# Writing out every loop of a hand-scheduled GAT and expert-FFN kernel as straight code

## The chip, the core and the metric

The kernel runs on one core of a Trainium2 chip. A core has five engines that run their own instruction streams: TensorE (PE, with its weight loads as PEld), VectorE (DVE), ScalarE (ACT), GpSimd (POOL) and SyncE (SP, which issues most DMAs). The metric is the device time of one execution in microseconds (us); less is better.

## What is computed

The input x is 64 batches of 128 tokens with 128 features. A graph attention layer and a mixture-of-experts layer follow each other, each on a layer-normalised input and each added to it:

```python
x = x + gnn(layernorm(x), adj, W, a)
x = x + ffn(layernorm(x), Wr, br, W1, b1, W2, b2, gamma, beta)

def gnn(x, adj, W, a):                 # 4 heads of 32 features
    Wh = einsum('bnf,hfd->bhnd', x, W)
    e = leaky(ei[:, :, :, None] + ej[:, :, None, :])      # slope 0.2, masked by adj
    h = einsum('bhij,bhjd->bhid', softmax(e), Wh)
    return elu(h)

def ffn(x, ...):                       # 8 experts, 2 are chosen for each batch
    # routing from the mean over the batch's tokens; top 2, softmax of their weights
    h = gelu(x @ W1[e] + b1[e]);  y = h @ W2[e] + b2[e]
    return layernorm(sum_of_2(w * y) + x) * gamma + beta
```

The router looks at all batches before it chooses, so no batch can enter the expert layer before all have left the attention layer.

## The kernel before

The 64 batches are worked in 16 groups of 4 (`GROUPS`, `GRP`). All addresses and all waits are written by hand; each engine has its own program, and the engines meet at semaphores. Each stage is a step function of an engine, `step(n, q)`, in which n is the step and q = n % 2 chooses one of two buffers. A step works on group n and, further down its pipeline, on the groups before it. The helper `groups` runs a step function: the first `peel` steps are written out with n as a Python number, the steps up to `hi` run in a hardware loop (`eng.Fori`) that does two steps an iteration, with n as a register expression, and `drain` steps after them are written out again. The tests `isinstance(n, int)` in the steps are true only in written-out steps, and `due` and `wait` leave out what a written-out step doesn't need.

In a looped step, each address that depends on n and each wait for a count that depends on n is computed with register instructions on the engine. In addition `wait_apart`, in a looped step only, puts a subtraction and an addition on a register and two waits for `setup_done`, long satisfied, ahead of the wait proper. Quoted:

```python
def wait_apart(eng, s, n):
    if not isinstance(n, int):
        eng.reg_alu(counts[eng], n - 1, 1, ALU.add)
        n = counts[eng]
        eng.wait_ge(setup_done, 1)
        eng.wait_ge(setup_done, 1)
    wait(eng, s, n)
```

The stages, in the order of time:

- **A** (`a_step`): layer norm of x, its transposition, the projection by W. GpSimd computes 1/std (L338, L340) and a shift (L362, L365), VectorE the statistics (L514, L521) and half of the normalised values, ScalarE the other half and the copies out of PSUM, TensorE L928 and L936. SyncE meanwhile lays constants into the tiles `ROWS`, `LX` and `LM`, in one queue, and behind them sends the projected ej through DRAM (`ej_dram`, L281) into `ROWS` (L283) and into `LX` and `LM` (L287).
- **T** (`t_step`): for each batch, two matmuls (L965, L966) and a maximum over them on VectorE (L571). The first matmul waits for the first half of `ROWS<-ej_dram`, among others. GpSimd then makes the parts of `em_dram`.
- **X** (`x_step`): the attention. TensorE makes the scores (L1020, L1025, L1026), ScalarE a relu of them (L855), VectorE the sum `dif` (L619), ScalarE its exp `prb` (L860), TensorE the weighted sum (L985). For the group before: VectorE divides (L584, L588) and takes the minimum with 0 into `slot_b` (L643), ScalarE takes its exp (L865), VectorE makes the elu (L633), GpSimd adds it to X (L434), VectorE takes statistics (L514, L521), GpSimd 1/std and the normalised values `zs` (L338, L340, L345, L347), TensorE transposes them (L1001), and ScalarE keeps them (L875).
- **Routing**: straight code on all engines, and the expert biases through `mix_dram`.
- **F** (`f_step`): ScalarE fetches the two chosen experts' W1 for each batch (L893), TensorE multiplies (L1082), ScalarE takes the gelu (L909), TensorE multiplies by W2 (L1105). GpSimd prepares for group n the normalised input and the mixed bias in `slot_a` (L345, L347, L460) and x + beta (L465), then 1/std of group n-1 (L338, L340). VectorE in step n weights and adds for group n-1 (L727, L735), then for group n-2 subtracts the mean and multiplies by gamma (L754), takes statistics of n-1 (L743), finishes the output of n-2 (L765), and aggregates for n-1 (L748). GpSimd's L465 waits for L765 of the group two before it, L754 waits for L340, and TensorE's first L1105 of group g waits for L735 of group g-2.

GpSimd runs n = 2 to 15 of A, 6 to 15 of X and 4 to 15 of F in loops; VectorE n = 4 to 7 and 12 to 15 of A, most of T, and the same as GpSimd of X and F.

Of the kernel before, what the change touches and what calls it, by code (L numbers as in the profile page):

```python
# [47 lines left out]
def gat_moe_kernel(nc, x, adj, gat_w, gat_a, wr, br, w1, b1, w2, b2, gamma, beta,  # L48
# [13 lines left out]
    with ExitStack() as ctx:  # L62
# [138 lines left out]
        def groups(eng, step, lo, hi, peel, drain, between=None):  # L201

            for n in range(lo, lo + peel):
                step(n, n % 2)
            if between:
                between()
            with eng.Fori((lo + peel) // 2, hi // 2) as i:
                for q in range(2):  # L210
                    step(i * 2 + q, q)
            for n in range(hi, hi + drain):
                step(n, n % 2)

        def due(n, lo=0, hi=GROUPS):
# [37 lines left out]
        def _(sp):  # L253
# [69 lines left out]
            def store(n, q):  # L323
                wait(sp, f_o, GRP * (n + 1))
                sp.dma_start(out[bass.ds(n * GRP, GRP)].rearrange("b p f -> p b f"),
                             elu[:, q, :].rearrange("p (b f) -> p b f", f=P)).then_inc(stored[q], 16)

            groups(sp, store, 0, GROUPS, 2, 0)
            for q in range(2):
                sp.wait_ge(stored[q], 16 * GROUPS // 2)  # L330

        @block.gpsimd
        def _(pool):
# [21 lines left out]
            def a_step(n, q):  # L355
# [9 lines left out]
                nc.gpsimd.tensor_tensor(shift[:, q, 0:VA], zero[:, 0:VA], shift[:, q, 0:VA], ALU.subtract).then_inc(a_shift, 1)  # L365

            groups(pool, a_step, 0, GROUPS, 2, 0)

            linked = [0]
# [56 lines left out]
            def x_step(n, q):  # L426
# [9 lines left out]
                if due(g):  # L436
# [5 lines left out]
                    nc.gpsimd.tensor_copy(rstd2[:, at(g, GRP)], rstd[:, r, :]).then_inc(x_keep, 1)  # L442

            groups(pool, x_step, 0, GROUPS, 6, 5)

            def f_step(n, q):
# [709 lines left out]
```

## Time and profile before

| what | value |
|---|---|
| time, median of 3 runs | 366.92 us (366.4 to 367.94) |
| the profiled execution, first to last instruction | 364.4 us |
| TensorE busy | 296.8 us (81%) |
| VectorE busy | 294.5 us (81%) |
| ScalarE busy | 247.2 us (68%) |
| GpSimd busy | 217.3 us (60%) |
| mean granted TensorE clock | 0.936 of full |
| instruction queues of the DMA engines | 22 packets, 0.26 MB |

The median of the runs is 2.5 us above the profiled span, which leaves out what lies before the first and behind the last instruction. Busy shares are means over stages with different limits, so they say little of what a change is worth; the rows below are read by stage. In the timelines each line is one instruction or several alike in a row: start, duration, engine, line, operation, what it writes and reads, its shape, how many, and in brackets how long the engine was idle before it and what ended that. Where an operation's row shows no input shape, its address came from a register.

### The profile page before, as it was taken

The numbers are of one execution on the slowest core, as the hardware profiler recorded it, in microseconds if no ns is written. First come the engines' busy times: TensorE is split into PE (matmuls) and PEld (weight loads), VectorE is DVE, ScalarE is ACT, GpSimd is POOL, SyncE is SP. The second block draws the span as 40 slices with busy tenths as digits, with TensorE's granted clock in tenths as the row PEclk, the third lists the DMA queues.
The fourth block names the chain that finished last, engine by engine and source line by source line (L and its number), as shares of the span: only waits on it lengthen the run. The fifth ranks groups of instructions, "written<-read, shape, count | busy, mean of one in ns | idle before, by whom it ended". The sixth has DMA issues, their size and how long they took to land.

```text
span 364.4 us, 9318 instructions
## 1 busy us (share of the span) xinstructions
PE 296.8 (81%) x2146; PEld 240.0 (66%) x2147; DVE 294.5 (81%) x974; ACT 247.2 (68%) x746; POOL 217.3 (60%) x290
## 2 busy tenths in 40 slices
PE   0375879999999998899989743999999999999800
PEld 0364762312688776777767622999999999999800
DVE  6787749999679887888878974049999999999995
ACT  5388670000688788777887545799999999999400
POOL 7677541080726766567656850077777778777781
PEclk9999899999999999999999755799999999999965
DMA  7994420201010000000610000091111112011112
GB/s 221 290 426 102 53 49 3 43 2 43 0 41 6 1 3 0 0 0 0 208 39 0 1 0 3 27 405 63 32 33 29 29 29 57 29 29 29 32 54 58
DMA packets 22495, 22.48 MB, mean 62 GB/s; under 512 B 5983, under 2 KB 19895, under 8 KB 22071
## 3 DMA queue, kind: packets, MB, share of 16 engines
q1 hardware_dynamic: 22041, 21.83, 20.3%
q10 hardware_dynamic: 432, 0.39, 0.4%
q8 instruction: 9, 0.15, 0.2%
q14 instruction: 13, 0.11, 0.1%
HBM read 12.28 MB, written 4.82 MB: 47 GB/s over the span
## 4 chain that ended last, share of the span: by engine, by line
PE 56%; DVE 15%; issue 9%; ACT 8%; POOL 3%; DMA 2%; ACTq 1%; DVEq 1%; POOLq 1%; SPq 0%
PE PS L1082 17%; PE PS L1105 16%; PE PS L985 8%; PE PS L965 5%; ACT WH L875 3%; PE PS L966 3%; ACT prb L860 2%; DVE dif L619 2%; POOL rstd L340 2%; PE PS L1020 2%; DVE stats L514 2%; DVE slot_b L643 2%; PE PS L1026 2%; PE PS L1025 2%; DMA ROWS<-em_dram 2%
## 5 line engine op out<-in xcount | busy, mean ns | idle before, releaser
L985 PEld LDWEIGHTS PS<-WH,prb 128*128 128x128 f32 x512 | 65.9, 194 | 21.4 <-issue 12.9
L985 PE MATMUL PS<-WH,prb 128*128 (+1 forms) x512 | 66.4, 273 | 9.7 <-ACT prb L860 9.6
L1082 PE MATMUL PS<-WH,ROWS 128*128 (+1 forms) x512 | 70.4, 282 | 2.1 <-ACT ROWS L893 2.1
L1082 PEld LDWEIGHTS PS<-WH,ROWS 128*128 128x128 f32 x512 | 64.6, 198 | 2.6 <-issue 2.3
L619 DVE TENSOR_TENSOR dif<-lre,PS 128x512 f32<-128x512 f32 x64 | 43.7, 683 | 16.9 <-ACT lre L855 16.4
L855 ACT ACTIVATE lre<-PS 128x512 f32<-128x512 f32 x64 | 38.7, 605 | 24.9 <-PE PS L1020 22.2
L340 POOL TENSOR_TENSOR rstd<-rstd,neg_half 128x4 f32<-128x4 f32 x48 | 50.6, 1054 | 4.0
L893 ACT ACTIVATE ROWS<-LM 128x258 f32 x128 | 47.5, 434 | 0.9 <-issue 0.8
L754 DVE SCALAR_TENSOR_TENSOR dif<-slot_b,mv,gammab 128x128 f32<-128x128 f32 x64 | 40.3, 688 | 5.0 <-POOL rstd L340 5.0
L860 ACT ACTIVATE prb<-dif 128x512 f32<-128x512 f32 x64 | 40.8, 637 | 2.0 <-DVE dif L619 1.9
L571 DVE TENSOR_REDUCE mx<-PS 128x512 f32 (+1 forms) x64 | 38.4, 678 | 3.5 <-PE PS L966 3.5
L909 ACT ACTIVATE prb<-PS,ROWS 128x128 f32<-128x128 f32 x128 | 36.7, 372 | 5.2 <-ACT ROWS L893 3.0
L909 ACT ACTIVATE hexp<-PS,ROWS 128x128 f32<-128x128 f32 x128 | 36.7, 372 | 2.4 <-PE PS L1082 2.1
L460 POOL TENSOR_TENSOR slot_a<-slot_a,ROWS 128x512 f32<-128x512 f32 x16 | 20.5, 1279 | 26.5 <-DMA ROWS<-mix_dram 22.9
L338 POOL TENSOR_SCALAR rstd<-mv 128x4 f32<-128x4 f32 x48 | 11.6, 241 | 38.4 <-DVE mv L521 31.4
L1105 PE MATMUL PS<-ROWS,prb 128*128 x256 | 33.9, 275 | 0.0
L1105 PE MATMUL PS<-ROWS,hexp 128*128 x256 | 33.6, 275 | 0.0
L1105 PEld LDWEIGHTS PS<-ROWS,prb 128*128 128x128 f32 x256 | 31.1, 192 | 0.2 <-issue 0.2
L1105 PEld LDWEIGHTS PS<-ROWS,hexp 128*128 128x128 f32 x256 | 31.1, 192 | 0.0
L465 POOL TENSOR_TENSOR lre<-X,betab 128x512 f32<-128x512 f32 x16 | 20.4, 1276 | 17.8 <-DVE elu L765 17.8
L928 PE MATMUL PS<-ident,slot_a 128*128 128x128 f32 x64 | 11.6, 310 | 21.5 <-DVE slot_a L532 17.6
L514 DVE BATCH_NORM_STATS2 stats<-X 128x6 f32 (+1 forms) x128 | 27.7, 276 | 0.1
(140 smaller groups left out, 591.5 us busy)
## 6 DMA issues: line engine op xcount, KB each, us to landing
out<-elu SPq DMA_DIRECT2D x16, 256.0 KB, 2.3
ROWS<-mix_dram SPq DMA_DIRECT2D x1, 3072.0 KB, 13.2
LX<-ROWS SPq DMA_DIRECT2D x1, 2048.0 KB, 15.9
LM<-ROWS SPq DMA_DIRECT2D x1, 2048.0 KB, 13.5
LM<-in_L_ffn_W SPq DMA_DIRECT2D x1, 1024.0 KB
ROWS<-in_L_ffn_W SPq DMA_DIRECT2D x2, 512.0 KB
ROWS<-mix_dram SPq DMA_DIRECT2D x2, 512.0 KB, 4.5
ROWS<-prb SPq DMA_DIRECT2D x1, 768.0 KB
```

Source lines behind the costliest of these rows:

```text
L340: nc.gpsimd.tensor_tensor(rstd[:, q, :], rstd[:, q, :], neg_half[:, :], ALU.pow).then_inc(done, 1)
L514: nc.vector.bn_stats(stats[:, q, 6 * k:6 * k + 6], batches(X, n * GRP + k, 1)).then_inc(done, 1)
L571: nc.vector.tensor_reduce(mx[:, at(b, HEADS)], PS[:, k, :].rearrange("p (h j) -> p h j", j=P), AX.X, ALU.max).then_inc(t_mx, 1)
L619: nc.vector.tensor_tensor(dif[:, k % 2, :], lre[:, k % 2, :], PS[:, 2 + k % 2, :], ALU.add).then_inc(x_d, 1)
L754: nc.vector.scalar_tensor_tensor(dif[:, q, k * P:k * P + P], slot_b[:, q, k * P:k * P + P], mv[:, q, 2 * k:2 * k + 1], gammab[:, :], ALU.s ...
L855: nc.scalar.activation(lre[:, k % 2, :], PS[:, k % 2, :], ACT.Relu, scale=1 / ALPHA - 1).then_inc(x_l, 1)
L860: nc.scalar.activation(prb[:, (k + 1) % 2, :], dif[:, (k + 1) % 2, :], ACT.Exp, scale=ALPHA).then_inc(x_p, 1)
L893: nc.scalar.activation(w1s[:, q, k, j, :], W1T[:, bass.ds(e * SLOTW, SLOTW)], ACT.Identity).then_inc(f_w, 1)
L909: nc.scalar.activation(hid(k)[:, m * P:m * P + P], PS[:, k, m * P:m * P + P], ACT.Gelu, bias=w1s[:, q, k, j, FF + c:FF + c + 1]).then_inc( ...
L985: last = nc.tensor.matmul(PS[:, bank, o:o + AVW], prb[:, k % 2, h * P:h * P + P], v, start=True, stop=True)
L1082: last = nc.tensor.matmul(PS[:, k, m * P:m * P + P], w1s[:, q, k, j, c * P:c * P + P], zt, start=True, stop=True)
L1105: last = nc.tensor.matmul(o, hid(kk)[:, m * P:m * P + P], W2T[:, bass.ds(e * FC * P + f * P, P)], start=f == 0, stop=f == FC - 1)
```

## The change

`groups` no longer makes a loop. All steps from `lo` to `hi + drain` are written out, with n a Python number, and `between` keeps its place ahead of step `lo + peel`. So all addresses and all counts in waits are constants, the branch and the register instructions are gone, `wait_apart` is `wait` everywhere, and every `isinstance(n, int)` is true. The addresses of expert weights still come from registers, since they depend on the data.

```diff
-            for n in range(lo, lo + peel):
-                step(n, n % 2)
-            if between:
-                between()
-            with eng.Fori((lo + peel) // 2, hi // 2) as i:
-                for q in range(2):
-                    step(i * 2 + q, q)
-            for n in range(hi, hi + drain):
+            for n in range(lo, hi + drain):
+                if between and n == lo + peel:
+                    between()
                 step(n, n % 2)
```

In F one thing moves with it: GpSimd's step 4 waits for the third part of `mix_dram` itself (`n == g`), as well as step 3.

## Rows read from the trace of the kernel before

**Rows 1.** The chain that ended last, 338 to 364 us: start, us, what
```profile
342.22 1.79 PE PS L1105 x16
```

**Rows 2.** GpSimd's timeline in F: start, us, line, op, tiles, [idle before]
```profile
253.29 1.28 POOL L465 TENSOR_TENSOR lre<-X,betab 128x512 f32<-128x512 f32 x1 [2.05 <-DVE elu L765]
...
256.98 1.04 POOL L347 TENSOR_TENSOR slot_a<-slot_a,rstd 128x512 f32<-128x512 f32 x1
258.10 1.27 POOL L460 TENSOR_TENSOR slot_a<-slot_a,ROWS 128x512 f32<-128x512 f32 x1
261.75 1.28 POOL L465 TENSOR_TENSOR lre<-X,betab 128x512 f32<-128x512 f32 x1 [2.38 <-DVE elu L765]
...
274.52 1.27 POOL L460 TENSOR_TENSOR slot_a<-slot_a,ROWS 128x512 f32<-128x512 f32 x1 [0.27 <-POOL slot_a L347]
276.91 1.28 POOL L465 TENSOR_TENSOR lre<-X,betab 128x512 f32<-128x512 f32 x1 [1.11 <-DVE elu L765]
...
352.66 1.27 POOL L465 TENSOR_TENSOR lre<-X,betab 128x512 f32<-128x512 f32 x1 [1.11 <-DVE elu L765]
```

**Rows 3.** VectorE's timeline in F
```profile
255.92 3.86 DVE L754 SCALAR_TENSOR_TENSOR dif<-slot_b,mv,gammab 128x128 f32<-128x128 f32 x4 [0.25 <-POOL rstd L340]
...
272.07 2.59 DVE L754 SCALAR_TENSOR_TENSOR dif<-slot_b,mv,gammab 128x128 f32<-128x128 f32 x4 [0.34 <-POOL rstd L340]
...
338.80 1.12 DVE L735 SCALAR_TENSOR_TENSOR slot_b<-PS,wtok,zs 128x128 f32<-128x128 f32 x4
```

**Rows 4.** TensorE's timeline in F
```profile
340.25 1.08 PE L1105 MATMUL PS<-ROWS,prb 128*128 x8
```

**Rows 5.** VectorE's timeline, 258.18 to 259.4 alone
```profile
258.09 1.43 DVE L754 SCALAR_TENSOR_TENSOR dif<-slot_b,mv,gammab 128x128 f32<-128x128 f32 x1
```

**Rows 6.** ScalarE's timeline in X, 116 to 146 and 202 to 206
```profile
121.68 0.27 ACT L875 ACTIVATE WH<-PS 128x128 f32<-128x128 f32 x1
...
128.69 0.27 ACT L875 ACTIVATE WH<-PS 128x128 f32<-128x128 f32 x1
...
135.69 0.63 ACT L865 ACTIVATE hexp<-slot_b 128x512 f32<-128x512 f32 x1 [0.33 <-DVE slot_b L643]
...
203.43 0.26 ACT L875 ACTIVATE WH<-PS 128x128 f32 x1
```

**Rows 7.** VectorE's timeline in X
```profile
127.52 0.43 DVE L643 TENSOR_SCALAR slot_b<-slot_a 128x512 f32<-128x512 f32 x1
...
134.94 0.63 DVE L643 TENSOR_SCALAR slot_b<-slot_a 128x512 f32<-128x512 f32 x1
```

**Rows 8.** GpSimd's timeline in X
```profile
134.01 1.28 POOL L434 TENSOR_TENSOR X<-X,elu 128x512 f32 x1 [0.40 <-DVE elu L633]
```

**Rows 9.** The chain that ended last, 15 to 54 us
```profile
26.68 1.04 POOL rstd L340
...
29.09 1.04 POOL rstd L340
...
31.19 1.04 POOL rstd L340
```

**Rows 10.** SyncE's timeline, 8 to 93 us
```profile
48.40 0.28 SPq L283 DMA_DIRECT2D ROWS<-ej_dram  x1
```

**Rows 11.** The chain that ended last, 83 to 92 us
```profile
86.17 5.51 DMA ROWS<-em_dram
```

**Rows 12.** The reductions of L571: ns min/median/max, first and last start
```profile
L571 DVE TENSOR_REDUCE mx<-PS x64: 677/677/692, 54.1 to 91.8; 128x512 f32 x48, 128x4 f32<-128x512 f32 x16
```

**Rows 13.** TensorE's timeline, 47 to 55 us
```profile
53.50 0.38 PE L965 MATMUL PS<-mask,identb 128*128 128x512 bf16 x1 [0.43 <-ACT WH L827]
...
53.93 0.38 PE L965 MATMUL PS<-mask,identb 128*128 128x512 bf16 x1
```

**Rows 14.** Stretches: busy us of PE, PEld, DVE, ACT, POOL; clock; DMA; GB/s
```profile
33.30:36.30 3.00, 0.28 (x3) 0.08 (x1) 1.99 (x11) 2.40 (x7) 2.53 (x6) 1.00 0.65 82
37.72:41.13 3.41, 3.41 (x18) 3.29 (x17) 2.94 (x16) 2.31 (x6) 0.97 (x2) 0.50 0.56 71
```

## The prediction

> **What bounds the kernel now.** I read the views in this order: the chain that ended last, to see which engine closes each stage; the timelines of GpSimd and VectorE in a stretch that is already straight code and in one that is a loop, beside each other; ScalarE's timeline in the attention stage in the same way; then SyncE's queue and the clock around the start of the maximum stage. The kernel itself holds the experiment: `groups` writes the first steps of each loop out and loops over the rest, so for every step the trace shows one form beside the other.
>
> The stages, by the loops of the kernel: A (`a_step`, to about 53.5 us), T (`t_step`, to 92.4), X (`x_step`, to about 217), the routing, and F (`f_step`, 225 to the end). The last matmuls of F end at 344.0 [rows 1], yet the span is 364.4: the last 20 us are VectorE and GpSimd working off groups that TensorE delivered long ago. So F is set by a ring between those two, not by TensorE. In the loop GpSimd's L465 starts at 261.75 (n = 3) and 352.66 (n = 15), twelve steps in 90.91 us, 7.576 each [rows 2], while TensorE needs 7.15 a step: sixteen matmuls in 1.79 [rows 1], and 64 in a step. TensorE can't run much further ahead: before group g it waits for VectorE's L735 of group g-2; the last such wait ended at 339.92 and the matmuls began at 340.25 [rows 3, 4].
>
> **F, step by step.** The ring is: L465 (n), L338 and L340 (n-1), VectorE's four L754, four L743, four L765, then L465 (n+1). Inside it GpSimd also runs L345, L347 and L460 for group n. L754 reads two SBUF tensors, and no L754 finishes while one of these three runs. In the loop each of the three is preceded by register work (the row shows 0.27 us idle ahead of L460), and one L754 slips into the gap between L345 and L347, another between L347 and L460: the four take 2.59 us [rows 2, 3]. In the written-out step n = 3 there is no register work: L347 (256.98, 1.04 long) ends at 258.02 and L460 starts at 258.10. The L754 that started at 258.09 lost that race and took 1.43, until L460 was done; the four took 3.86 [rows 2, 3, 5]. So the straight step, L465 at 253.29 to L465 at 261.75, both engines in straight code, takes 8.46 us [rows 2]. The instruction overhead which the change removes is here what lets VectorE in.
>
> The change makes all twelve intervals from L465 of n = 3 like that: 12 x (8.46 - 7.576) = +10.6 us. In n = 4 an additional wait for the third part of `mix_dram` now stands between L347 and L460 (in the loop it was taken a step earlier); it widens one gap, for which I take off 0.3: +10.3. Everything else in F lies beside the ring: ScalarE's and TensorE's steps of 7.15 fit into 8.46, and TensorE will be held by the L735 of g-2. The tail after L465 of n = 15 is written out already and stays. Bounds: if one more L754 slips through in each step, the step is some 0.26 shorter (the pitch of L735, four in 1.12 [rows 3]): +7.4; if it is 0.1 longer: +11.8.
>
> **X.** The chain here goes through ScalarE: exp of the attention, L865, L875, L855, L860, TensorE. L865 waits for VectorE's L643 by 0.33 us in the loop, and in straight code it doesn't wait [rows 6]. L643 takes 0.63 in the loop and 0.43 in straight code [rows 7], since GpSimd's L434, which it can't overlap, starts late behind register work (0.40 idle [rows 8]); VectorE's own register work adds the rest. The written-out steps n = 4 and n = 5 start L875 at 121.68 and 128.69: 7.01. From n = 5 to n = 15 it is ten steps in 74.74, 7.474 each [rows 6]. All straight: 10 x (7.01 - 7.474) = -4.6 us. The wait that is latest then is L865 behind L860 and TensorE's L1020, which no loop overhead touches. Bounds: -5.2 (another 0.06 a step) and -3.5 (a quarter of it not had). Nothing downstream of X waits for a transfer of its own timing: the loads of the expert weights are issued by SyncE's wait in X and move with it.
>
> **A and T.** A's loop steps take 2.41 and 2.10 alternately, the longer ones with the branch [rows 9]; over its thirteen looped steps at 2.0 to 2.1, A would end 2 to 4 us earlier. None of it is had. T starts at 53.50 because its first matmul needs `ROWS<-ej_dram`, which SyncE issued at 48.40, last in a queue of constant transfers that no engine's loop delays [rows 10]. That row shows no landing; the same kind of transfer of `em_dram` took 5.51 from issue to the last wait [rows 11], which puts this one at about 53.5. T's 64 reductions come every 0.60 us, looped or not (54.1 to 91.8 [rows 12]): 0. What is new: TensorE, idle for 0.43 us before T now [rows 13], will be idle for 2.4 to 4.4. When it was idle for most of 33.3 to 36.3, the granted clock read 0.50 (1.2 GHz) from 37.72 to 41.13 [rows 14]. T's pair of matmuls comes every 0.43 at full clock [rows 13], so every 0.86 at half clock, longer than the 0.60 of VectorE. Four batches of that are +1.1 us; nothing gives it back. Bounds: 0 (the clock holds) and +2.1 (eight batches). I take +1.1.
>
> **Routing.** Straight already. Where the clock rises again after the router may move with the shift of X: 0, bounds -1 and +1. Code loading: straight code is longer. I take 0, since the written-out step of F shows no idle time that a wait doesn't explain [rows 2, 3].
>
> **Sum**: +10.3 - 4.6 + 1.1 = +6.8 us on a span of 364.4 gives 371.2. The median of the runs is 366.92, 2.5 above the span, so 373.7 us. A measurement of this kernel can tell about 0.5% from no change, 1.8 us.
>
> **A rule weighed.** The rows show that L754 and GpSimd's tensor operations exclude each other, and that with a gap of 0.08 GpSimd wins [rows 2, 5]. The Trainium skill, "SBUF — State Buffer", section "Who interferes with whom", says the ports that both use are an exclusive lock, for a VectorE instruction with two SBUF inputs against a GpSimd instruction that reads SBUF, and that whichever starts first holds it for its whole instruction. By its letter the L754 at 258.09 should have beaten the L460 at 258.10, and the first rival below would be the result, 358.9. The trace shows the opposite of that letter, though by 0.01 us only, which is why the rival has a chance.
>
> **The rivals.** (1) Faster: VectorE wins the short gaps. Then the ring closes as in the loop, where L465 follows 1.12 behind L460's end (275.79 to 276.91); in straight code L460 ends 6.08 after L465 (253.29 to 259.37), so the step is 7.20 [rows 2]: 12 x (7.20 - 7.576) = -4.5, and 366.9 - 4.5 - 4.6 + 1.1 = 358.9. It decides at one point: who follows at L347's end. For it: in the loop a gap of 0.27 lets one in. Against: the written-out step. (2) Mixed: half of the steps slip. +2.7 - 4.6 + 1.1, so 366 to 368, about the same. (3) Slower still: the straight code has to be loaded, and loads hold an engine, or TensorE, now held in each F step, drops to half clock; from 379 up. Against: the written-out steps show neither; TensorE would still be busy for 7.15 of 8.46.
>
> **How the numbers follow.** Forecast 0.74, rival 1 0.12, rival 2 0.07, rival 3 0.07. The forecast's own range: from +7.4 - 5.2 + 0 - 1 = +1.2 to +11.8 - 3.5 + 2.1 + 1 = +11.4, 368.1 to 378.3. Rival 2 is taken in below: 367.0 to 378.3, which leaves out rivals 1 and 3. Faster by over 0.5% is rival 1 and a little of 2: 0.14. Same: 0.08. Slower: 0.78.
>
> **What would show it.** L465's starts in F 8.4 to 8.5 apart from the first to the last, the four L754 together at 3.8 to 3.9, gaps of 0.08 between L345, L347 and L460, idle time of TensorE in F that VectorE's L735 ends; in X L875 every 7.0 us and no wait of L865 for L643; T's start still at 53.5 and half clock for some us behind it. The prediction is wrong if an L754 gets in between L347 and L460 in most steps, if X's step stays above 7.3, or if A's end moves T's start.

## The result, and the profile after

The median after is 373.85 us (four runs, 373.46 to 374.15) against 366.99 before on the same chip: a ratio of 1.0189, with a 95% interval of 1.0171 to 1.0207. 373.7 was forecast. The profiled span went from 364.4 to 371.5 us. In the kernel after, every line from L209 on has a number lower by 5: L465 is now L460, L460 is L455, L754 is L749, and so on.

**F.** GpSimd's timeline of the kernel after, the rows that answer to [rows 2]; n = 3, n = 4, a step in the middle, and n = 15:

```profile
259.25 1.28 POOL L460 TENSOR_TENSOR lre<-X,betab 128x512 f32<-128x512 f32 x1 [2.38 <-DVE elu L760]
...
267.57 1.28 POOL L460 TENSOR_TENSOR lre<-X,betab 128x512 f32<-128x512 f32 x1 [2.05 <-DVE elu L760]
...
284.35 1.27 POOL L460 TENSOR_TENSOR lre<-X,betab 128x512 f32<-128x512 f32 x1 [2.31 <-DVE elu L760]
...
286.91 1.04 POOL L340 TENSOR_TENSOR slot_a<-X,mv 128x512 f32<-128x512 f32 x1
288.03 1.04 POOL L342 TENSOR_TENSOR slot_a<-slot_a,rstd 128x512 f32<-128x512 f32 x1
289.15 1.27 POOL L455 TENSOR_TENSOR slot_a<-slot_a,ROWS 128x512 f32<-128x512 f32 x1
292.74 1.29 POOL L460 TENSOR_TENSOR lre<-X,betab 128x512 f32<-128x512 f32 x1 [2.32 <-DVE elu L760]
...
359.86 1.26 POOL L460 TENSOR_TENSOR lre<-X,betab 128x512 f32<-128x512 f32 x1 [2.31 <-DVE elu L760]
```

Subtract starts: 259.25 to 359.86 is twelve steps in 100.61 us, 8.38 each, where the loop took 7.576. L340 ends at 287.95, L342 at 289.07: both gaps are 0.08. Only the step from n = 3 to n = 4 took 8.32. There L342 ends at 263.98 and L455 starts 0.14 later, since one more wait stands between them, and one L749 got in:

```profile
262.94 1.04 POOL L342 TENSOR_TENSOR slot_a<-slot_a,rstd 128x512 f32<-128x512 f32 x1
264.12 1.40 POOL L455 TENSOR_TENSOR slot_a<-slot_a,ROWS 128x512 f32<-128x512 f32 x1
```

Next VectorE's timeline of the same step, which answers to [rows 3], and then the third L749 alone (as [rows 5]):

```profile
286.97 3.86 DVE L749 SCALAR_TENSOR_TENSOR dif<-slot_b,mv,gammab 128x128 f32<-128x128 f32 x4 [0.23 <-POOL rstd L335]
290.75 0.86 DVE L738 BATCH_NORM_STATS2 stats<-slot_b 128x6 f32<-128x128 f32 x4
291.54 1.12 DVE L760 SCALAR_TENSOR_TENSOR elu<-dif,rstd,lre 128x128 f32<-128x128 f32 x4
```

```profile
289.14 1.43 DVE L749 SCALAR_TENSOR_TENSOR dif<-slot_b,mv,gammab 128x128 f32<-128x128 f32 x1
```

One L749 completes with the end of each GpSimd operation and none in a gap; the one from 289.14 waits out L455, which began 0.01 us later in the record. And TensorE's waits from 240 to 352 us:

```profile
PE PS L1100 <- DVE slot_b L730: 6.1, 7, 1.0
```

TensorE is held by VectorE now, seven times by up to 1.0 us.

**X.** ScalarE's timeline, which answers to [rows 6], VectorE's L638, which answers to [rows 7], and ScalarE's L860 in the same step (the old L865 of [rows 6]):

```profile
130.90 0.27 ACT L870 ACTIVATE WH<-PS 128x128 f32<-128x128 f32 x1
...
200.99 0.27 ACT L870 ACTIVATE WH<-PS 128x128 f32<-128x128 f32 x1
```

```profile
171.79 0.43 DVE L638 TENSOR_SCALAR slot_b<-slot_a 128x512 f32<-128x512 f32 x1
```

```profile
172.43 0.62 ACT L860 ACTIVATE hexp<-slot_b 128x512 f32<-128x512 f32 x1
```

n = 5 to n = 15 took 70.09 us, 7.01 each, against 74.74. In the middle of X, L638 has the short duration. L860 has no idle time ahead of it, and from n = 5 to 15 ScalarE no longer waits for L638 at all.

**A's end and T's start.** TensorE's timeline (compare [rows 13]), the reductions (compare [rows 12]), and the stretch at half clock (compare [rows 14]; columns as there). Of L566 the three durations are the least, the median and the longest:

```profile
47.16 2.22 PE L931 MATMUL PS<-wx,slot_b 128*128 128x136 f32 x16
54.20 0.58 PE L960 MATMUL PS<-mask,identb 128*128 128x512 bf16 x1 [4.82 <-DMA ROWS<-ej_dram]
...
55.01 0.63 PE L960 MATMUL PS<-mask,identb 128*128 128x512 bf16 x1
...
55.86 0.63 PE L960 MATMUL PS<-mask,identb 128*128 128x512 bf16 x1
```

```profile
L566 DVE TENSOR_REDUCE mx<-PS x64: 680/680/693, 55.2 to 94.2; 128x4 f32<-128x512 f32 x64
```

```profile
52.44:59.27 6.83, 5.07 (x12) 1.75 (x13) 3.37 (x5) 0.00 (x0) 0.00 (x0) 0.50 0.13 26
```

TensorE is idle for 4.82 us ahead of T, from 49.38 to 54.20. From 52.44 to 59.27, 6.83 us, its granted clock is 1.2 GHz, and there the pairs come every 0.85 us. The transfer it waits for was also issued later. SyncE's timeline, which answers to [rows 10]:

```profile
48.95 0.28 SPq L278 DMA_DIRECT2D ROWS<-ej_dram  x1
```

**The account of the change** (by the profiled spans, 7.2 us before their rounding to 364.4 and 371.5):

| stretch | before | after | change |
|---|---|---|---|
| last reduction of T starts | 91.81 | 94.17 | +2.36 |
| from there to the first L870 of n = 4 in X (121.68, 123.89) | 29.87 | 29.72 | -0.15 |
| n = 4 to 15 of X | 81.75 | 77.10 | -4.65 |
| routing and start of F, to GpSimd's x + beta of n = 3 | 58.32 | 58.26 | -0.06 |
| n = 3 to 15 of F | 90.91 | 100.61 | +9.70 |
| tail | 11.7 | 11.7 | 0.0 |

### The profile page after: what moved, and what is told of

The parts are those of the page before. It is cut to its first block, busy times and chain, and to the rows that moved or that the text cites. A ratio compares the mean times of both kernels' runs of the same rounds, so it can differ in the third digit from the quotient of the medians.

```text
span 371.5 us, 7486 instructions
## 1 busy us (share of the span) xinstructions
PE 299.2 (81%) x2146; PEld 239.4 (64%) x2146; DVE 304.8 (82%) x974; ACT 245.3 (66%) x745; POOL 216.7 (58%) x290
## 3 DMA queue, kind: packets, MB, share of 16 engines
HBM read 12.28 MB, written 4.82 MB: 46 GB/s over the span
## 4 chain that ended last, share of the span: by engine, by line
PE 31%; DVE 23%; ACT 10%; POOL 9%; issue 9%; SPq 8%; DMA 8%; ACTq 0%; POOLq 0%; DVEq 0%
DVE dif L749 11%; PE PS L980 9%; PE PS L960 5%; POOL lre L460 4%; POOL rstd L335 4%; DVE elu L760 4%; SPq L270 4%; DMA LM<-ROWS 4%; PE PS L1077 3%; ACT WH L870 3%; PE PS L961 3%; ACT prb L855 3%; DVE stats L738 3%; PE PS L1015 2%; SPq L255 2%
## 5 line engine op out<-in xcount | busy, mean ns | idle before, releaser
L980 PEld LDWEIGHTS PS<-WH,prb 128*128 128x128 f32 x512 | 65.0, 191 | 16.7 <-ACT prb L855 11.3
L1077 PE MATMUL PS<-WH,ROWS 128*128 128x128 f32 x512 | 70.6, 283 | 2.1 <-ACT ROWS L888 2.1
L980 PE MATMUL PS<-WH,prb 128*128 128x64 f32 x512 | 65.6, 271 | 5.0 <-ACT prb L855 4.9
L749 DVE SCALAR_TENSOR_TENSOR dif<-slot_b,mv,gammab 128x128 f32<-128x128 f32 x64 | 55.5, 925 | 3.9 <-POOL rstd L335 3.9
L566 DVE TENSOR_REDUCE mx<-PS 128x4 f32<-128x512 f32 x64 | 38.8, 682 | 8.8 <-PE PS L961 8.7
L1100 PE MATMUL PS<-ROWS,prb 128*128 x256 | 34.7, 278 | 6.1 <-DVE slot_b L730 6.1
L460 POOL TENSOR_TENSOR lre<-X,betab 128x512 f32<-128x512 f32 x16 | 20.4, 1274 | 31.9 <-DVE elu L760 31.9
L455 POOL TENSOR_TENSOR slot_a<-slot_a,ROWS 128x512 f32<-128x512 f32 x16 | 20.6, 1286 | 24.4 <-DMA ROWS<-mix_dram 23.1
L960 PE MATMUL PS<-mask,identb 128*128 128x512 bf16 x64 | 26.2, 410 | 4.9 <-DMA ROWS<-ej_dram 4.8
L509 DVE BATCH_NORM_STATS2 stats<-X 128x6 f32<-128x128 f32 x128 | 27.6, 277 | 0.0
```

What stands on the lines that cost most here:

```text
L566: nc.vector.tensor_reduce(mx[:, at(b, HEADS)], PS[:, k, :].rearrange("p (h j) -> p h j", j=P), AX.X, ALU.max).then_inc(t_mx, 1)
L749: nc.vector.scalar_tensor_tensor(dif[:, q, k * P:k * P + P], slot_b[:, q, k * P:k * P + P], mv[:, q, 2 * k:2 * k + 1], gammab[:, :], ALU.s ...
L960: nc.tensor.matmul(PS[:, k, :], identb[:, :], mask4[:, :], start=True, stop=False)
L980: last = nc.tensor.matmul(PS[:, bank, o:o + AVW], prb[:, k % 2, h * P:h * P + P], v, start=True, stop=True)
L1077: last = nc.tensor.matmul(PS[:, k, m * P:m * P + P], w1s[:, q, k, j, c * P:c * P + P], zt, start=True, stop=True)
L1100: last = nc.tensor.matmul(o, hid(kk)[:, m * P:m * P + P], W2T[:, bass.ds(e * FC * P + f * P, P)], start=f == 0, stop=f == FC - 1)
```

## The experiments

Ratios are against the kernel before on the same chip, with 95% intervals; "step of F" is the distance between GpSimd's starts of x + beta.

### Which part does what

**`x_only`**: the kernel before with only `x_step` written out, on all engines. **`pool_f_only`**: the kernel before with only GpSimd's `f_step` written out. Both use this edit of `groups`, with another condition:

```diff
+        def written_out(eng, step):
+            return step.__name__ == 'x_step'     # pool_f_only: 'f_step' and eng is nc.gpsimd
         def groups(eng, step, lo, hi, peel, drain, between=None):
+            if written_out(eng, step):
+                for n in range(lo, hi + drain):
+                    if between and n == lo + peel:
+                        between()
+                    step(n, n % 2)
+                return
```

> The kernel before, with the loops of the attention stage X alone written out, on all engines. My theory: X gives 4.65 us (L875 every 7.01 us from n = 5 to 15 in place of 7.47), and neither F nor T moves: 362.3 us. The rival that the straight code of X costs its gain back, or that the gain comes from fewer instructions everywhere and not from this chain: 365 to 367.

> The kernel before, with GpSimd's loop of F alone written out; VectorE keeps its loop. My theory: all of F's loss comes from GpSimd's closed gaps, so the step of F is 8.4 us and the time 376 to 377 us. The rival that VectorE's own straight code takes part (it comes to L754 earlier or later against GpSimd): a step well below 8.2, 367 to 374 us. The rival that loading of straight code costs it: nothing of size here, about 367.

Measured: `x_only` 364.16 us, 0.9904 (0.9875 to 0.9933); its step of X is 7.01 (129.54 to 199.62), its step of F 7.58. `pool_f_only` 377.66 us, 1.0275 (1.0248 to 1.0301); its step of F is 8.38 (261.89 to 362.44), with VectorE still looped. X gains and F loses, and one engine's loop is enough for the whole loss. `x_only` was expected at 362.3 and came out 1.9 us above it. In its trace the span is 2.0 us shorter, where the steps of X gave 4.7: X began 0.85 us later than before (L875's counterpart of n = 4 at 122.53), 0.55 of which lies in T, whose first reduction started at 54.68; and 1.8 us were lost between X and F ("The small write" below).

**`all_but_pool_f`**: everything written out except GpSimd's `f_step`, with the same helper, `not (step.__name__ == 'f_step' and eng is nc.gpsimd)`.

> All loops written out but GpSimd's of F. My theory: the loss of F is gone, the gain of X stays, and so does the slow start of T: F's step 7.5 to 7.58 us, 363.5 us. The rival that VectorE's or TensorE's straight code in F costs something of its own: above 366.

Measured: 363.47 us, 0.9889 (0.9851 to 0.9928). GpSimd's timeline:

```profile
285.67 1.06 POOL L356 TENSOR_TENSOR slot_a<-slot_a,rstd 128x512 f32<-128x512 f32 x1 [0.25 <-POOL slot_a L354]
287.00 1.27 POOL L469 TENSOR_TENSOR slot_a<-slot_a,ROWS 128x512 f32<-128x512 f32 x1 [0.27 <-POOL slot_a L356]
289.38 1.27 POOL L474 TENSOR_TENSOR lre<-X,betab 128x512 f32<-128x512 f32 x1 [1.12 <-DVE elu L774]
```

The gaps of 0.25 and 0.27 are back, and the step of F is 7.58 with straight code on the four other engines. So the loss hangs on GpSimd's instruction stream alone.

### Is it the gap?

**`gap1`, `gap2`, `gap4`**: the kernel after, with one, two or four waits that are long satisfied ahead of L342 and L455 in F. Nothing else is changed; the loop had two such waits in `wait_apart`, beside its register work.

```diff
                 nc.gpsimd.tensor_tensor(... ALU.subtract).then_inc(done, 1)
+                for _ in range(2 if done is f_z else 0):
+                    pool.wait_ge(setup_done, 1)
                 wait_apart(pool, done, 2 * n + 1)
...
+                    for _ in range(2):
+                        pool.wait_ge(setup_done, 1)
                     wait_apart(pool, f_z, 2 * (n + 1))
```

> The changed kernel, with two waits for a semaphore that has long been set put ahead of L342 (the old L347) and of L455 (the old L460) in F on GpSimd: more instructions, no other work. My theory: the gap of 0.08 becomes about 0.2, one L749 gets into each, F's step falls from 8.39 to 7.4 to 7.6, and the time to 362 to 365 us. The rival that straight code is slower in F for another reason (loading, TensorE's waits): no gain, 374 us.

> As the kernel with two waits ahead of each of the two GpSimd instructions, but with one. My theory: what counts is whether the gap is long enough for the waiting L754 of VectorE to get in; the single additional wait of step n = 4 in the changed kernel made a gap of 0.14 us, and one got in there. So one wait does it too: F's step 7.35 to 7.5 us, 362 us. The rival that the gain grows with the length of the gap: a step between 7.5 and 8.3.

> With four waits ahead of each of the two. My theory: one L754 gets in as with two, and the longer gaps lie on the ring: F's step 7.6 to 7.7 us, 364 to 365 us. The rival that a longer gap lets more of VectorE in and shortens the step: below 7.4, under 361 us.

Measured: `gap2` 362.27 us, 0.9845 (0.9809 to 0.9882); `gap1` 362.36 us, 0.9852 (0.9825 to 0.9879); `gap4` 361.36 us, 0.9831 (0.98 to 0.9861). The step of F is 7.47 in all three (one of the twelve in `gap2` is 7.67). GpSimd's timeline of `gap2`:

```profile
285.00 1.04 POOL L340 TENSOR_TENSOR slot_a<-X,mv 128x512 f32<-128x512 f32 x1
286.21 1.14 POOL L344 TENSOR_TENSOR slot_a<-slot_a,rstd 128x512 f32<-128x512 f32 x1 [0.17 <-POOL slot_a L340]
287.52 1.37 POOL L459 TENSOR_TENSOR slot_a<-slot_a,ROWS 128x512 f32<-128x512 f32 x1 [0.17 <-POOL slot_a L344]
289.91 1.27 POOL L464 TENSOR_TENSOR lre<-X,betab 128x512 f32<-128x512 f32 x1 [1.02 <-DVE elu L764]
```

and VectorE's, the four together, then the second of them alone:

```profile
285.06 2.70 DVE L753 SCALAR_TENSOR_TENSOR dif<-slot_b,mv,gammab 128x128 f32<-128x128 f32 x4 [0.24 <-POOL rstd L335]
287.69 0.86 DVE L742 BATCH_NORM_STATS2 stats<-slot_b 128x6 f32<-128x128 f32 x4
288.47 1.36 DVE L764 SCALAR_TENSOR_TENSOR elu<-dif,rstd,lre 128x128 f32<-128x128 f32 x4
```

```profile
286.12 0.34 DVE L753 SCALAR_TENSOR_TENSOR dif<-slot_b,mv,gammab 128x128 f32<-128x128 f32 x1
```

The second one takes 0.34 at L340's end instead of 1.20, another does the same at L344's end, and it is GpSimd that is held: L344 takes 1.14 instead of 1.04, L459 1.37 instead of 1.27. The four L753 take 2.70 instead of 3.86, the four L764 1.36 instead of 1.12, since the first of these now meets L459: -1.16 + 0.24 = -0.92, the step's 8.38 to 7.47. One wait makes the gaps 0.14 and does the same; GpSimd's timeline of `gap1`:

```profile
289.84 1.04 POOL L340 TENSOR_TENSOR slot_a<-X,mv 128x512 f32<-128x512 f32 x1
291.03 1.17 POOL L344 TENSOR_TENSOR slot_a<-slot_a,rstd 128x512 f32<-128x512 f32 x1
292.34 1.40 POOL L459 TENSOR_TENSOR slot_a<-slot_a,ROWS 128x512 f32<-128x512 f32 x1
```

The point that decides lies between a gap of 0.08 and one of 0.14. One thing stays open: every gap into which an L749 or its counterpart got held one instruction more than a gap of 0.08, a wait or register work. No run made the gap longer without one, so that its length counts, and not the wait itself, is the likely reading and not a shown one. `gap4` missed its expectation: its gaps are 0.17, as with two waits, so the third and fourth wait cost no time, and the run is a second look at `gap2`'s F and tells nothing of wider gaps.

**`swap`**: the kernel after, with VectorE's statistics of the next group (L738) ahead of L749, so that fewer of them meet GpSimd.

```diff
-                    if due(g - 1):
-                        scaled()
                     if due(g):
                         measure(0, GRP)
                     if due(g - 1):
+                        scaled()
+                    if due(g - 1):
                         outputs()
```

> The changed kernel, with VectorE's order in F changed: its four L743, which read one tile, ahead of its four L754, which wait for GpSimd; no gap is added. My theory of the ring: the last of the four L754 still ends about 0.4 us behind the end of L460, but the 0.78 us of L743 no longer lie between it and L765. F's step falls from 8.39 to 7.6 us and the time to 364.5 us. The rival that the order of VectorE's work is not on the ring: no change, 373.8.

Measured: 365.61 us, 0.9952 (0.9931 to 0.9973). GpSimd's and then VectorE's timeline:

```profile
288.29 1.27 POOL L455 TENSOR_TENSOR slot_a<-slot_a,ROWS 128x512 f32<-128x512 f32 x1
291.23 1.27 POOL L460 TENSOR_TENSOR lre<-X,betab 128x512 f32<-128x512 f32 x1 [1.67 <-DVE elu L760]
```

```profile
285.89 0.87 DVE L738 BATCH_NORM_STATS2 stats<-slot_b 128x6 f32<-128x128 f32 x4
286.69 3.29 DVE L749 SCALAR_TENSOR_TENSOR dif<-slot_b,mv,gammab 128x128 f32<-128x128 f32 x4
290.01 1.14 DVE L760 SCALAR_TENSOR_TENSOR elu<-dif,rstd,lre 128x128 f32<-128x128 f32 x4
```

L738 runs beside GpSimd's L340 at its usual 0.87, and the step of F is 7.74, though the gaps are still 0.08. The order on the ring matters, as expected; a step of 7.6 and 364.5 us were expected, so the gain was 0.14 a step too small.

### The clock ahead of T

**`warm`**: the kernel after, with 20 matmuls on constants, whose result nobody reads, before the wait that starts T. **`gap2_warm`**: both edits.

```diff
+                if isinstance(n, int) and n == 0:
+                    for _ in range(20):
+                        nc.tensor.matmul(PS[:, 6, :], identb[:, :], mask4[:, :], start=True, stop=True)
                 if isinstance(n, int) and n % HG == 0:
                     pe.wait_ge(ej_rows[n // HG], 16)
```

> The changed kernel, with 20 matmuls whose result nobody reads, into a bank that is free then, ahead of TensorE's wait for ROWS<-ej_dram at the start of T. My theory: the granted clock stays at full over T's start, its first reductions come every 0.60 us and not every 0.85, and the time is 1.2 to 1.6 us shorter, 372.4 us. The rival that the slow start of T is not TensorE's clock, or that it is given back later: 373.8 us.

> The changed kernel with two waits ahead of each of the two GpSimd instructions in F and with the 20 idle matmuls ahead of T. My theory: both gains add, the one with gaps less 1.3: 361.0 us, below both the kernel before and the changed one. The rival that they don't add, since a clock that is kept in T is lost later: 362.3.

Measured: `warm` 372.53 us, 1.014 (1.0108 to 1.0172); `gap2_warm` 360.91 us, 0.98 (0.9756 to 0.9843). Its median is the lowest of all, and it is faster than both kernels, but its interval overlaps those of `gap1`, `gap2` and `gap4`. TensorE's timeline of `warm`, and the stretch that was at half clock after the change:

```profile
49.07 4.48 PE L957 MATMUL PS<-mask,identb 128*128 128x512 bf16 x20
53.95 0.39 PE L963 MATMUL PS<-mask,identb 128*128 128x512 bf16 x1 [0.40 <-DMA ROWS<-ej_dram]
...
54.39 0.38 PE L963 MATMUL PS<-mask,identb 128*128 128x512 bf16 x1
```

```profile
52.44:59.27 6.83, 6.43 (x28) 1.96 (x25) 4.68 (x8) 0.00 (x0) 0.00 (x0) 1.00 0.12 23
```

With the clock held, the pairs come every 0.44, and T's reductions start from 54.59 to 92.27, 37.68 us as before, against 38.92. The intervals of `warm` and of the change just touch (1.0172 and 1.0171), so the median's -1.3 alone would prove little; the trace of T is what shows it.

**`a_looped`**: everything written out except `a_step` (`step.__name__ != 'a_step'` in the helper), so that TensorE isn't idle ahead of T.

> All loops written out but those of A. My theory: written out, A ends 3 to 4 us earlier for nothing, and the wait for ROWS<-ej_dram then costs TensorE its clock. With A in loops T starts when it did and at full clock: 1.2 to 1.6 us less than with all written out, 372.4 us. The rival that A's straight code is worth something further on: 373.8 or above.

Measured: 373.28 us, 1.015 (1.012 to 1.0181). T is as in the kernel before (reductions from 54.18 to 91.86, full clock), X starts 2.0 us earlier than after the change, the step of F is 8.38 as expected, and yet x + beta of n = 3 starts at 259.375, as after the change (259.25). The 2 us were lost again between X and F. The 372.4 that was expected was missed by 0.9, and the ratio's interval overlaps that of the change, so only the trace of T speaks for the clock here, not the time.

### The small write between routing and F

SyncE writes the mixed expert biases to DRAM (`mix_dram<-b2mix`), waits for it to land, and reads them back, and GpSimd's first step of F waits for that. In the kernel after, the DMA issues from 230.8 to 233 us (line, count, KB each, us to landing):

```profile
mix_dram<-b2mix SPq DMA_DIRECT2D x1, 32.0 KB, 1.8
```

In `a_looped`, from 229.1 to 233 us, the queues (packets, MB, share of 16 engines) and the issues:

```profile
q8 instruction: 1, 0.02, 2.5%
q14 instruction: 1, 0.01, 0.6%
...
mix_dram<-b2mix SPq DMA_DIRECT2D x1, 32.0 KB, 3.3
```

and in `x_only`, from 229 to 234:

```profile
q8 instruction: 1, 0.02, 1.6%
q14 instruction: 1, 0.01, 0.4%
...
mix_dram<-b2mix SPq DMA_DIRECT2D x1, 32.0 KB, 3.5
```

In these two a load of 16 KB of instructions falls within 1.1 us behind the write's issue, and the write takes 3.3 and 3.5 us to land. In the eleven other traces, before and after among them, no such load falls there, and it takes 1.8; in nine of them a load of 8 KB falls 1.3 to 1.7 us ahead of the issue and does it no harm. In the two, GpSimd's first x + beta of F comes 1.9 and 1.8 us later behind L870 of n = 15 or its counterpart than in the kernel they are compared with. That accounts for nearly all that `a_looped` lost behind X, and for 1.8 of the 2.7 us that `x_only` fell short. No run moved the load alone, so it is a coincidence seen two times out of two and missing eleven times out of eleven, not a test.

### Both cures of F at once

**`swap_gap1_warm`**: the edits of `swap`, `gap1` and `warm`.

> The changed kernel with the new order, with one wait ahead of each of the two GpSimd instructions in F, and with the idle matmuls ahead of T. My theory: with the gaps the ring is closed by the end of L460 and the L765 behind it, so the order adds little to them: F's step 7.4 to 7.47 us, 360.5 us. The rival that the two cures add: a step of 7.15, at which TensorE is the bound, and 357 us.

Measured: 361.82 us, 0.9831 (0.9798 to 0.9864), 1.3 above the 360.5 expected; the step of F is 7.48, no better than `gap1`'s and far from the rival's 7.15. GpSimd's L459 and VectorE's L764 of one step:

```profile
286.54 1.40 POOL L459 TENSOR_TENSOR slot_a<-slot_a,ROWS 128x512 f32<-128x512 f32 x1
```

```profile
286.84 2.04 DVE L764 SCALAR_TENSOR_TENSOR elu<-dif,rstd,lre 128x128 f32<-128x128 f32 x4
```

The four L753 are down to 2.12, but now L764, which reads SBUF tensors as well, meets L459 (2.04 instead of 1.36). The ring closes through the end of L459 and three L764 in either order: the cures don't add.

### What is left: the clock of the router

`gap1` and `gap2` have the same step of F, and their spans are 358.7 and 361.6. TensorE's clock is at 0.5 from 205.78 to 229.67 in `gap1` and from 205.09 to 235.81 in `gap2`. VectorE's waits between X and n = 3 of F, in `gap2` (236 to 260 us) and then in `gap1` (236 to 258):

```profile
DVE zs L726 <- PE PS L1104: 4.1, 3, 2.8
```

```profile
DVE zs L726 <- PE PS L1104: 1.1, 2, 0.7
```

From L874 of n = 15 in X to x + beta of n = 3 it takes 58.8 in `gap2` and 56.6 in `gap1`. Across the thirteen traces the low stretch of the router is 23.9 us long five times, 27.3 twice (`before` and `x_only`) and 30.7 six times, and where it ends late F's second group is made at half speed. No edit here was aimed at it, so what picks the length stays open; by the two spans it moves the time by some 2 us and more, so versions with the same steps are best compared stage by stage.

## Why the prediction was right, and where its terms were off

- **F, predicted +10.3, measured +9.70.** The mechanism is the one predicted: gaps of 0.08, four L749 at 3.86, TensorE held by L730. `pool_f_only` (8.38 from GpSimd's stream alone), `all_but_pool_f` (7.58 without it) and `gap1` (7.47 with one wait more) put the loss in the closed gaps of GpSimd's stream, and one wait more took it back. The size was taken from the written-out step before n = 3, 8.46 long. That step holds a wait ahead of x + beta which only n = 3 has (the third part of `mix_dram`): 2.38 us idle against 2.31 to 2.32 in the later steps, 0.07 of each of twelve steps, 0.8 in all. The 0.3 taken off for n = 4 was too much: it saved 0.07 (8.32). The lower bound, one slip of 0.26 less in each step, comes to +7.5 by its own terms and not +7.4; nothing hangs on it.
- **X, predicted -4.6, measured -4.65.** Step 7.01, as in the two written-out steps of before.
- **A, predicted 0; T, predicted +1.1; measured +2.36 together.** A's gain was swallowed by the transfer, as predicted: TensorE is idle for 4.82 us instead of 0.43. The working of it was loose: 5.51 us from the issue at 48.40 is 53.9, not about 53.5, and [rows 13] puts the end of the old 0.43 us down to ScalarE. The landings decide for the prediction: the last part of the transfer landed at 53.37 before and at 54.07 after, and T's first matmul began 0.13 us later each time. The clock fell for 6.83 us; four batches at 0.85 instead of 0.60 had been allowed for. T's 64 reductions took 38.92 instead of 37.68, +1.24, and the first of them starts 1.12 later. Of the 1.12, 0.70 is in the start of the first matmul, and the rest, 0.42, is the first pair at half clock: clock +1.66. The 0.70 wasn't forecast, and by the prediction's own words a T that no longer starts at 53.5 counts against it. SyncE issued `ROWS<-ej_dram` at 48.95 instead of 48.40, and the transfer landed 5.12 instead of 4.97 us behind its issue. Neither is steady: over the thirteen traces the issue lies between 48.09 and 49.38, also among kernels with the same code up to there (`gap1` 48.26, `gap2` 49.38), and issuing the loads of x holds SyncE for 6.08 to 6.99 us, in no fixed relation to it. The forecast should have had this spread in its range. Where it comes from stays open, and also whether the straight code of A has a part in it: the issue came at 48.09 to 48.46 in the four traces in which A is looped, and at 48.26 to 49.38 in the nine in which it is not.
- **Routing and code loading, predicted 0, measured -0.06.** True for this kernel, but the ground given for it was too narrow: it looked for idle engines only. The small write shows another way in which a load of instructions may cost 1.5 us or more, through a transfer that F waits for; after the change none fell there.
- **The sum**, +6.8 predicted, +7.2 measured by the spans and +6.9 by the medians, is closer than its terms, and that is luck: F was too high by 0.6, A and T too low by 1.26, and the rest came out 0.3 lower.
- **The rivals.** Rival 1 (VectorE wins the short gaps, 7.20 a step) and rival 2 didn't come about at 0.08; L749 lost each gap of that length. But with 0.06 more, VectorE won both, and the step was 7.47: the rival's point of decision was named rightly, and it is close. Its price of 7.20 is for gaps of 0.08 and a GpSimd that nothing holds. In `gap2` the two gaps are 0.09 longer each, and GpSimd's two operations 0.10 each, together 0.38; L464 follows 1.02 behind L459's end instead of 1.12, and 7.20 becomes 7.47. (Rival 2's +2.7, half of the steps each way, is +2.9 by its own terms.) Rival 3: TensorE's clock stayed at 1.00 from 240 to 352 us.

The rule weighed ahead (the Trainium skill, "SBUF — State Buffer", section "Who interferes with whom": an exclusive lock for the whole instruction, and who issues first holds it) agrees with these traces on the lock, in both directions: L749 stretched from 0.34 to 1.43, and in `gap2` GpSimd's L344 stretched by 0.10. On who holds it, a start 0.01 us earlier in the record decides nothing: L749 at 289.14 lost to L455 at 289.15. With a start 0.07 to 0.10 earlier the first did hold it: the one at 286.12 in `gap2` won against L344 at 286.21. If the recorded starts were taken by the letter, the change would have come out near `gap2`'s 362, as an estimate; it came out at 373.85.

## What to carry to other kernels

Taking overhead out of an engine's stream can slow the kernel if another engine lived in the gaps: before unrolling, compare a written-out step with a looped one in the same trace, for each engine pair that shares a port, and check that the step taken as the reference holds no wait of its own. The cure is cheap where the gain of the unrolling is wanted too: a satisfied wait ahead of the operation that comes too early gave 0.9 us a step back. An engine that reaches a transfer earlier gains nothing, and TensorE pays for the idling with its clock.

## What the runs showed of the hardware beyond that

- A gap of 0.08 us between two GpSimd operations kept a waiting VectorE operation with two SBUF inputs out from n = 5 to 15 of F; a gap of 0.14, made by a wait, let it in in every step there, and then GpSimd's operation was recorded longer by its remainder (1.04 to 1.17, 1.27 to 1.40).
- The first wait that was already satisfied widened a gap by 0.06 us, the second by 0.03, the third and fourth by nothing (0.08, 0.14, 0.17, 0.17).
- A 32 KB write took 1.8 us to land eleven times and 3.3 and 3.5 us the two times that a load of instructions fell beside it.
- 20 matmuls without use, 4.48 us of TensorE's time that was idle anyway, kept its clock at 2.4 GHz and T at 0.60 a batch.
- Straight code ran 7486 instructions instead of 9318 and loaded 39 packets of instructions instead of 22, and the steps of X and F are no longer for it than the written-out steps of the kernel before (7.01 against 7.01, 8.38 against 8.46).
